# Tile 0's rounding sum and difference on GpSimd, with a base pass on ScalarE, and tile 2's silu ahead of tile 1's rounding

## What was changed

Tile 0's two rounding steps leave VectorE. ScalarE adds the base to tile 0's squared grid in a second pass, and GpSimd makes the sum and the difference. GpSimd's order becomes: hn 0, hn 1, sum 0, hn 2, difference 0, scaling 0, 1, 2. ScalarE's silu of tile 2 moves ahead of the grids of tiles 0 and 1, and VectorE goes from the `hidden` steps of tile 1 right on to those of tile 2.

```diff
+POOL_ROUNDS = (0,)
+        base = sb("base", [P, 1])
+            nc.gpsimd.memset(base[:, :], SQ_BASE).then_inc(base_ok, 1)
...
+            def sum_h(t):
+
+                pool.wait_ge(h_q[t], 1)
+                pool.wait_ge(hgrid_ok[t], 2)
+                nc.gpsimd.tensor_tensor(hv[t][:, :], hgrid[t][:, :], hn[t][:, :], ALU.add).then_inc(h_q[t], 1)
+
+            def difference_h(t):
+
+                pool.wait_ge(h_q[t], 2)
+                nc.gpsimd.tensor_tensor(hn[t][:, :], hgrid[t][:, :], hv[t][:, :], ALU.subtract).then_inc(h_q[t], 1)
+
             def requantise_h(t):
 
-                pool.wait_ge(h_v[t], 6)
+                if t in POOL_ROUNDS:
+                    pool.wait_ge(h_q[t], 3)
+                else:
+                    pool.wait_ge(h_v[t], 6)
...
             normalise_h(0)
             normalise_h(1)
+            sum_h(0)
+            normalise_h(2)
+            difference_h(0)
             requantise_h(0)
-            normalise_h(2)
             requantise_h(1)
             requantise_h(2)
...
                 nc.scalar.activation(hgrid[t][:, :], h_quotient(t), ACT.Square, scale=SQ_SCALE).then_inc(hgrid_ok[t], 1)
+                if t in POOL_ROUNDS:
+                    act.wait_ge(hgrid_ok[t], 1)
+                    nc.scalar.activation(hgrid[t][:, :], hgrid[t][:, :], ACT.Identity, bias=base[:, :]).then_inc(hgrid_ok[t], 1)
...
             down_weights()
+            silu(2)
             h_grid(0)
             xq_out(2)
             h_grid(1)
-            silu(2)
             silu(3)
...
             hidden(1, 0, 4)
-            round_h(0)
             hidden(2, 0, 4)
             round_h(1)
```

More of the change, by code:

```diff
@@ L207, in build @@
         s_out = sem("out_stored")
-        idle_ok = sem("idle_operand"); g_prep = sem("gpsimd_prep"); a_prep = sem("scalar_prep"); v_prep = sem("vector_prep")
+        idle_ok = sem("idle_operand"); base_ok = sem("grid_base"); g_prep = sem("gpsimd_prep"); a_prep = sem("scalar_prep"); v_prep = sem("vector_prep")
         p_prep = sem("tensor_prep")
```

## The computation

```python
def fp4_quant_dequant(x):                    # blocks of 16 in the last dim
    scale = max(abs(xb)) / 6.0               # per block
    xn = xb / scale
    idx = searchsorted(_MID, abs(xn))
    return _GRID[idx] * sign(xn) * scale     # _GRID = 0, .5, 1, 1.5, 2, 3, 4, 6

gate = fp4_linear(x, w_gate); y = fp4_linear(x, w_up)
h = silu(gate) * y                           # 352 columns
x = layernorm(x + fp4_linear(h, w_down))     # fp4_linear rounds h as well
```

## Where the time went without the edit

| | |
|---|---|
| time, median of 3 (range) | 112.97 us (112.74 to 113.24) |
| the profiled execution: its time, its span | 113.54 us, 111.7 us |
| spans of the 8 cores | 110.0 to 111.7 us |
| VectorE (DVE) busy | 95.4 us, 85% |
| TensorE (PE) busy | 84.1 us, 75% |
| GpSimd (POOL) busy | 73.7 us, 66% |
| ScalarE (ACT) busy | 65.4 us, 59% |

### One profiled run, no edit

How to read it: one execution, slowest core, us unless ns; L and a number is a source line. 1 busy time by engine, 2 the same in 40 slices (tenths; PEclk the granted TensorE clock), 3 DMA queues, 4 the chain that set the end, 5 groups by cost and what they waited for, 6 DMA issues and landing times.

```text
span 111.7 us, 1729 instructions; the slowest of 8 cores (110.0 to 111.7 us)
## 1 busy us (share of the span) xinstructions
PE 84.1 (75%) x537; PEld 50.9 (46%) x537; DVE 95.4 (85%) x155; ACT 65.4 (59%) x199; POOL 73.7 (66%) x100
## 2 busy tenths in 40 slices
PE   5979968685896499875388784974795997795960
PEld 4746845251752265421123252650782555345760
DVE  5379999999999799999999999985889979779700
ACT  4269748929978356873852633724438685345471
POOL 3504438999999856869987684399934570734751
PEclk9999999999679958999955799999999999999998
DMA  3992220000111100000000000000000000000011
GB/s 94 224 245 92 51 54 0 0 6 9 41 35 26 35 3 6 0 0 0 0 0 0 0 6 0 0 0 0 3 0 0 0 0 3 6 0 0 0 47 47
DMA packets 3081, 2.89 MB, mean 26 GB/s; under 512 B 512, under 2 KB 2688, under 8 KB 3072
## 3 DMA queue, kind: packets, MB, share of 16 engines
q1 hardware_dynamic: 3072, 2.78, 9.7%
HBM read 1.73 MB, written 0.26 MB: 18 GB/s over the span
## 4 chain that ended last, share of the span: by engine, by line
DVE 41%; POOL 20%; issue 14%; PE 12%; ACT 6%; SPq 3%; DMA 2%; POOLq 1%; DVEq 0%
DVE hh L830 12%; PE bank L1047 10%; DVE bank L822 9%; POOL pp L357 6%; SPq L297 3%; POOL rstd L367 2%; DVE bank L930 2%; POOL wn L414 2%; POOL hn L385 2%; POOL ve L365 2%; DMA du<-part 2%; DVE xsc L926 2%; DVE ham L949 1%; DVE hv L945 1%; POOL part L328 1%
## 5 line engine op out<-in xcount | busy, mean ns | idle before, releaser
L357 POOL TENSOR_TENSOR pp<-hh,crep 128x512 f32<-128x512 f32 x31 | 39.1, 1272 | 11.1 <-DVE hh L830 10.0
L830 DVE TENSOR_TENSOR_SCAN hh<-av,bank 128x512 f32<-128x512 f32 x32 | 38.5, 1207 | 0.0
L483 ACT ACTIVATE av<-bank,asc 128x255 f32<-128x255 f32 x64 | 26.5, 471 | 16.9 <-PE bank L1047 16.8
L1047 PE MATMUL bank<-du,sel 128*128 128x256 bf16 x104 | 20.4, 311 | 10.0 <-DVE hh L830 8.1
L822 DVE TENSOR_TENSOR bank<-bank,brep 128x512 f32<-128x512 f32 x32 | 21.6, 677 | 0.9 <-PE bank L1047 0.7
L1047 PEld LDWEIGHTS bank<-du,sel 128*128 128x128 bf16 x104 | 8.6, 107 | 23.6 <-DVE hh L830 13.7
L1047 PE MATMUL bank<-idle 128*128 128x512 bf16 (+1 forms) x57 | 14.4, 389 | 1.2 <-DVE idle L753 1.2
L1047 PE MATMUL bank<-pp,first 128*32 128x256 f32 x128 | 11.5, 439 | 1.5 <-DVE pp L839 1.5
L1047 PEld LDWEIGHTS bank<-idle 128*128 128x128 bf16 x57 | 6.2, 111 | 5.0 <-DVE idle L753 1.2
L1047 PE MATMUL bank<-x2T,wmix 128*128 128x128 f32 (+1 forms) x36 | 6.4, 321 | 2.1 <-ACT x2T L602 2.1
L1047 PE MATMUL bank<-part,selp 128*128 128x256 bf16 x48 | 5.7, 273 | 1.6 <-DVE hh L830 1.2
(11 more groups left out here) (165 smaller groups left out, 168.3 us busy)
## 6 DMA issues: line engine op xcount, KB each, us to landing
du<-part SPq DMA_DIRECT2D x24, 32.0 KB, 1.9
mat<-in_mats SPq DMA_DIRECT2D x1, 640.0 KB, 8.3
wq<-in_wq SPq DMA_DIRECT2D x1, 560.0 KB, 6.9
first<-in_first SPq DMA_DIRECT2D x1, 269.0 KB, 2.7
out_rows<-yo SPq DMA_DIRECT2D x4, 64.0 KB, 1.6
first<-in_first SPq DMA_DIRECT2D x1, 222.0 KB, 3.0
```

Source lines behind the costliest of these rows:

```text
L357: nc.gpsimd.tensor_tensor(seqs(pp[i % NH][:, :]), seqs(hh[i % NH][:, :]), slots(crep, i), ALU.mult).then_inc(read_g, 1)
L483: ins = nc.scalar.activation(a[:, k, 1:SEQ], dt[:, k, 1:SEQ], ACT.Exp, scale=asc[:, g:g + 1])
L830: nc.vector.tensor_tensor_scan(hh[i % NH][:, :], av[i % NB][:, :], bank[U_BANK[i % NU_BANK]][:, :], 0.0, ALU.mult, ALU.add).then_inc(state ...
L1047: return nc.tensor.matmul(o, lhsT, rhs, start=start, stop=stop, **kw)
```

## A guess before measuring

In the last 20 us no engine is full and the chain of waits, then TensorE's order, sets the end. Tile 1's transposes and the rest come 0.75 to 1.0 us later: 112.97 + 0.9 = 113.9 us, range 113.2 to 114.6.

## Measured

Change in run time: +0.68%.

| | before | after |
|---|---|---|
| time, median | 112.98 us (112.66 to 113.61) | 113.71 us (113.18 to 114.48) |
| ratio | | 1.0068, 95% interval 1.0046 to 1.009 |
| spans of the cores, profiled execution | 110.0 to 111.7 us | 110.5 to 111.7 us |

The change makes the kernel 0.7% slower, 0.77 us by the ratio. Busy times hardly move: this is the line of the page after (share of the span, then instructions).

What follows compares the result with a forecast made beforehand.

Steps and rivals of the forecast that it cites:

- tile 0's scaling product comes late on GpSimd: GpSimd's queue: tile 0's scaling product ends at 101.03, where before it ended at 98.11; tile 0's transposes start near 101.1.
- the idle 1.26 us: TensorE's idle time in the kernel before, into which the five fillers fitted; now they stand before tile 1's transposes.
- TensorE's own order: TensorE's queue: 0.33 transposes, 1.08 fillers; tile 1's transposes near 102.5, not 101.75; the rest 0.75 to 1.0 us later.
- GpSimd's terms: GpSimd from hn of tile 1's end, 97.33: sum 0.93, hn of tile 2 1.05, difference 0.93, scaling 0.79, to 101.03.
- GpSimd would not wait: Before GpSimd's sum: ScalarE finishes silu (0.40), square and base (0.50 each) by 96.9, before hn of tile 1 ends at 97.33.
- VectorE's gain: VectorE reaches tile 2 at 96.2, about 2 us sooner; given back at tile 2's squared grid, at about 102.7.
- The way to the other side: GpSimd's sum and difference near 0.5 us, done by 100.2, fillers fit idle time: 112.9 us; chance of within 0.5% 0.20.

## Review

### Why the prediction was right

The prediction was 113.9 us, from a sum of 0.9 us; measured were 113.71 us and, by the ratio, 0.77 us. The mechanism was the measured one. One part of its sum was mis-sized, and one wait in it wasn't foreseen. All positions are starts, in us after the start of tile 0's `hn`, its normalising product, on GpSimd. Fillers are the matmuls on idle data between TensorE's real ones, and the stage runs from that `hn` to the last instruction.

- **Main cause: tile 0's scaling product comes late on GpSimd, and five fillers stand behind tile 0's transposes on TensorE.** It was forecast that tile 0's transposes would start near 6.3 (101.1 less 94.81) and not at 4.1; they start at 6.35 on four cores and at 6.01 on the other four. It was forecast that fillers which had filled idle time would then be in front of tile 1's transposes; the idle 1.26 us is gone and the fillers' 1.08 us are in the chain of waits. Both halves of this were tested. With the fillers moved ahead of tile 0's transposes the kernel took 113.02 us, ratio to before 0.9989, and the stage was 0.66 us shorter than in the changed kernel. With sum, difference and scaling of tile 0 done ahead of tile 2's product on GpSimd it took 112.96, ratio 0.9994. Either undoes the loss, with the same work on every engine.
- **TensorE's own order passes the delay on.** From tile 0's transposes to tile 1's it was forecast to take 0.33 + 1.08 = 1.41 us; it took 1.46. The rest was forecast to follow with hardly a gap to take it up: tile 1's transposes are 0.53 or 0.87 us later, the last instruction 0.47 or 0.81. The forecast's own terms gave 0.75 (102.5 less 101.75); its 0.9 was a value between 0.75 and 1.0, and no row gives the rest.
- **The mis-sized part: GpSimd's terms.** The sum was priced at 0.93 and took 0.86 to 0.89, the difference at 0.93 and took 0.85. `hn` of tile 1 was taken over at the 1.05 us it had before and took 0.79: it had been slow because VectorE's rounding of tile 0 ran beside it, and the change itself took that away. Together that is about 0.4 us (0.26 + 0.04 + 0.08). Pauses between GpSimd's instructions, 0.11 us in front of the sum and 0.08 in front of the scaling product, weren't in the sum and took part of it back. So on four cores tile 0's transposes start 0.3 us sooner than forecast, at 6.01. This is the step that failed.
- **The wait that wasn't foreseen.** It was said that GpSimd would not wait, and it doesn't for the squared grid. But on the other four cores it waits 0.44 us for tile 2's reciprocal, as VectorE's scale step ahead of it takes 0.88 us and not 0.18 while GpSimd's sum runs. There the forecast of 6.3 held by two errors that cancel, which is luck, and so in part is the nearness of 0.77 to 0.9: on the cores without this wait the stage is only 0.47 us longer. With the operand of that step in PSUM it took 0.18 on all eight cores and the stage ended at 15.02 on each, where four had ended at 15.39; the kernel took 113.73 us, ratio to before 1.0048 (1.0019 to 1.0077), which doesn't tell whether its time got shorter.
- **VectorE's gain is given back.** It was forecast that tile 2's steps would come about 2 us sooner and that this would be lost at tile 2's squared grid, behind tile 0's late copy. Tile 2's reciprocal starts at 3.28 on core 6, which has the wait, and at 2.57 on core 1, which hasn't, against 4.75. The forecast let tile 2's silu start at 95.52, which it called the end of the gate product; the row is the up product's. The silu waits for both, and starts 0.74 after tile 0's `hn` where the forecast had 0.71, so this misreading cost nothing. Tile 2's grid starts at 7.38 (101.37 less 93.99), 0.5 sooner than forecast but 1.25 later than before (100.94 less 94.81). VectorE's last step starts at 10.39 on core 6 (104.38 less 93.99), at 10.05 on core 1 (104.21 less 94.16) and at 10.13 before (104.94 less 94.81): all but 0.08 us is given back, and on core 6 0.26 more.
- **The way to the other side**, by which the fillers would fit into the idle time as before and the kernel take 112.9 us, needed a sum and a difference of about 0.5 us each on GpSimd. They took 0.85 to 0.89.

The change has one half that gains. With tile 2's silu moved ahead and the rounding of tile 0 left on VectorE the kernel took 112.70 us, ratio to before 0.9968 (0.9945 to 0.9991), and every core ended the stage 0.32 us sooner. So the GpSimd half costs 0.8 us of the stage on four cores (15.05 less 14.25) and 1.1 on four, and the silu gives 0.3 of that back. The fillers' place accounts for 0.66 of it on either group: with them moved the stage is 14.39 or 14.73. With tile 0 done first on GpSimd it is 14.34 to 14.40, so of the two added products at most 0.15 us is left against the silu alone.

### What to carry to other kernels

Before moving work to an engine with idle time, write down the new order of its queue and find the first result that now comes later, then look at what stands behind that result's consumer in the consumer's queue: fillers meant for idle time turn into work on the path once the wait they filled has moved. A duration taken over from the trace holds only with the same neighbour: ask which other engine ran beside it, and whether the change takes that away or brings another in. And when a change has two parts, time each alone; here one, run alone, gained 0.3%, so the other cost 1.0% (1.0068 over 0.9968), which the sum of the two hides.

### What the runs showed of the hardware

A VectorE step on 22 columns, 0.18 us by itself, took 0.88 us when GpSimd's sum of 0.86 us had started 0.01 us ahead of it (96.34 and 96.35), and 0.18 us when the two started together. In the three traces that have this pair with the step's input in SBUF, it took 0.87 or 0.88 us on the nine cores where it started 8 to 19 ns after the sum, and 0.18 us on the fifteen where it started at most 3 ns after it or up to 8 ns ahead. It doesn't become longer by a fixed amount: it ends when the GpSimd product does. Tile 3's scale step, the same instruction, started 0.05 us behind a GpSimd product of 0.79 us and took 0.77 (99.51 and 99.56). On core 1 of the kernel that did tile 0's sum, difference and scaling ahead of tile 2's product it started 0.36 us behind one of 0.78 us and took 0.47:

```profile
99.08 0.78 POOL L388 TENSOR_TENSOR hn<-hv,hri 128x352 f32<-128x352 f32 x1
...
99.44 0.47 DVE L974 TENSOR_SCALAR hsc<-ham 128x22 f32<-128x22 f32 x1
```

In these three it ended 0.03 to 0.05 us after the product. With its input in PSUM tile 2's step took 0.18 us even on the five cores where the sum had started 10 to 15 ns ahead, while tile 3's step, its input still in SBUF, took 0.42 or 0.43 on all eight. VectorE's first rounding step, with two inputs in SBUF, took 1.02 us instead of 0.52 when it started 0.15 us behind a GpSimd product of 0.79 us: it ended 0.38 us after that product did. The other way round, GpSimd loses less: its sum took 0.89 or 0.90 us instead of 0.86 where the small step had gone first, and its product took 1.05 instead of 0.79 where it started 0.12 us behind a rounding step of 0.53 (96.16 and 96.28). The order of start, to about a hundredth of a microsecond, so decides on which of two otherwise equal cores the small step is the long one.

The Trainium skill, SBUF — State Buffer, section Who interferes with whom, says that a VectorE instruction in a two-port mode contends with GpSimd, that one with two SBUF inputs contends with a GpSimd instruction that reads SBUF, and that whichever issues first has the shared ports for the whole instruction while the other is blocked: the order of issue decides and not the shape. The 0.88 and 0.18 us of the two groups of cores agree with that, and so does the end of the small step just behind the product's; no row shows in which mode the step ran. The sum, 0.03 to 0.04 us longer behind a small step recorded with 0.18, was not held for the whole of it.
